# TensorE multiplies a constant into free PSUM banks while it waits, from the gated Mamba output to the router's products

## The chip, the core and the metric

The kernel runs as one program on one core of a Trainium2 chip. The metric is the device time of one execution in microseconds (us); the time before is the median of three runs. A profile of one further execution gives the trace. Engines are named as in the profile: PE is TensorE (PEld its weight loads), DVE is VectorE, ACT is ScalarE, POOL is GpSimd, SP is SyncE. TensorE has two clock levels here, 2.4 GHz (granted clock 1.00 in the rows) and 1.2 GHz (0.50).

## The reference

The input x has 1024 tokens (4 x 256) of 256 features. Four residual blocks follow one another:

```
x = x + mamba(ctx, layernorm(x))            # state-space scan, gated: y * silu(z)
x = x + bitlinear_ffn(layernorm(x))         # rms norm, 8-bit rounding, ternary weights, relu^2, again
x = x + layernorm(x) @ attention(ctx)^T     # attention weights come from ctx alone
x = x + moe(layernorm(x))                   # router logits, softmax, top 8 of 64 experts, silu(gate) * up, down
```

In the bit-linear layers each row is normed, scaled by 127 over its largest magnitude and rounded; the weights are rounded to -1, 0 and 1. The router is a product of the normed rows with a 256 x 64 matrix in float32.

## The kernel before, in words

The 1024 tokens are 8 tiles (t = 0 to 7) of 128 rows. Each engine has one instruction stream, written out by hand in order, and the streams meet only at semaphores: a wait holds back everything behind it on its engine. No planner sets the order.

The part that the change touches is the stream of TensorE from line 1197 to line 1291, in five stages.

**Gating.** After the last of 32 scan steps VectorE gates the Mamba output in two halves (gate_y, L542); TensorE transposes the gated tiles 0 to 3 and then 4 to 7 (L1200) into banks 0 to 3, and VectorE adds them to x (L607), takes statistics (L583), norms and scales (L623 to L634). ScalarE scales the rows (L982) and VectorE rounds them to q1 (L639).

**FFN.** `ffn_turn_in(g)` transposes half of q1 (L1209) into bank 6 or 7. `ffn_up(t)` multiplies a tile with the first weight (L1219: four products of 512 columns) into banks 0 and 1 or 2 and 3. ScalarE takes relu (L993), square (L997), the root for the tile before (L1002) and the sum of squares (L1005). POOL multiplies by a gain (`hg`, L412). VectorE takes the largest magnitude (`ffn_max`, L674) and quantizes (`ffn_quant`, L661 to L670, among them two passes over 128x1024, L665 and L670). `ffn_turn(t)` transposes the quantized tile (L1227) into bank 4 or 5, ScalarE copies it out (L1012), and `ffn_down(t)` multiplies it with the second weight (L1236) into bank 6 or 7; VectorE adds the result to x (L683). The loop over j issues on TensorE, for each j, up(j), turn(j-2) and down(j-3), with turn_in(1) ahead of up(2).

**Attention.** `turn_ln("at", ...)` transposes the normed tiles (L1252, norm at L598), two tiles to a bank, ScalarE copies each bank out (L1023), and `attend` multiplies with the attention weights (L1267, float32); VectorE adds (L702). The order is turn tiles 0 to 3, attend 0 and 1, turn 4 and 5, attend 2 and 3, turn 6 and 7, attend 4 to 7.

**Router.** The same with `turn_ln("ro", ...)` for tiles 0 to 3, `gate_logits` for them (L1283: float32 products of 64 columns), and again for tiles 4 to 7. A float32 product appears in the trace as two rows of L1267 or L1283, a transpose as one row. VectorE takes the largest logit (L721) after each half, and softmax, top 8 and the slots of the tokens follow (L722 to L818).

**Experts.** From about 299 us TensorE goes through 127 segments (L1334, L1353, L1362, L1371); gathers by POOL (L438) and the last sums end the kernel.

The five lines that set the order in the FFN:

```python
            ffn_turn_in(0)
            for j in range(NT + 3):
                if j == 2:
                    ffn_turn_in(1)
                for off, part_ in ((0, ffn_up), (-2, ffn_turn), (-3, ffn_down)):
```

Of the kernel before, what the change touches and what calls it, by code (L numbers as in the profile page):

```python
# [8 lines left out]
BF16 = mybir.dt.bfloat16  # L9
# [5 lines left out]
P = 128  # L15
# [23 lines left out]
def mamba_ffn_attention_moe(nc, a, out, xln_dram, y_dram):  # L39
# [12 lines left out]
    NT = T // P  # L52
# [14 lines left out]
    with ExitStack() as ctx:  # L67
        def sb(name, shape, dt=F32):
            return ctx.enter_context(nc.sbuf_tensor(name, shape, dt))

        def sem(name):
            return ctx.enter_context(nc.semaphore(name))
# [21 lines left out]
        small = sb("small", [P, 812])  # L94
        ps = ctx.enter_context(nc.psum_tensor("ps", [P, 8, 512], F32))

        def bank(i, n=1):
            return ps[:, i:i + n, :].rearrange("p a c -> p (a c)")
# [62 lines left out]
        s = {n: sem(n) for n in names}  # L161
# [58 lines left out]
        at = GATHERS * ROW  # L220
# [15 lines left out]
        def acc(t):  # L236

            return bank(t // 2)[:, (t % 2) * DM:(t % 2 + 1) * DM]

        def expert_of_segment(i):  # L240

            return E - 1 - (i - TK)
# [17 lines left out]
        def _(sp):  # L260
# [46 lines left out]
            def load_w2(i):  # L307
                if i < TK:
                    sp.load(expert_of[i % 2], te_row[0:1, i:i + 1])
                    at_ = sp.snap(expert_of[i % 2], min_val=0, max_val=(E - 1) * WB)  # L310
                    w2_rows = a["L1_ffn_w2"].rearrange("e p d -> (e p d)")[bass.ds(at_ * (I * H // WB), I * H)].rearrange("(p d) -> p d", p=I)
                else:
                    w2_rows = a["L1_ffn_w2"][expert_of_segment(i)]
                sp.dma_start(w2_buf[i % W2_RING][0:I, :], w2_rows).then_inc(w2_in[i % W2_RING], 16)
# [28 lines left out]
        @block.gpsimd  # L343
        def _(pool):
            st = Steps(pool, s["pool_chain"])
            st.add(pool.memset(ident[:], 0.0))
            st.add(pool.memset(identb[:], 0.0))
            st.add(pool.memset(sel, 0.0))
# [80 lines left out]
            for q, (t, k) in enumerate(pick_order):  # L429
                n = t * K + K - 1 - k  # L430
# [441 lines left out]
        def _(act):  # L872
# [182 lines left out]
            def copy_g(i):  # L1055
                if i >= TK:
                    act.load(tile_regs[i % 2], tau_row[0:1, expert_of_segment(i):expert_of_segment(i) + 1])
                    at_ = act.snap(tile_regs[i % 2], min_val=0, max_val=(TK - 1) * GT)
                    act.wait_ge(s["m_gT"], TK)
                    act.wait_ge(s["m_w"], TK)  # L1060
                    act.wait_ge(s["m_act"], i - 2)
                    act.copy(gs_buf[i % 3][:, 0:DM + 1], big[:, bass.ds(at_, DM + 1)]).then_inc(s["m_gs"], 1)  # L1062
# [20 lines left out]

        @block.tensor
        def _(pe):
            pe.wait_ge(s["consts"], 1)
            pe.wait_ge(loaded["ctx"], 16)
            for t in range(NT):
# [78 lines left out]
            for m in range(STEPS):  # L1167
                n, t = m % DS, m // 2
# [26 lines left out]
                    ins.then_inc(s["attT_ps"], 1)  # L1195

            for t in range(NT):
                pe.wait_ge(s["y_ready"], 1 + t // (NT // 2))
                for h in range(NH):
                    ins = pe.transpose(ps[:, t // 2, ((t % 2) * NH + h) * P:((t % 2) * NH + h + 1) * P], du[:, h, t * P:(t + 1) * P], ident[:])  # L1200
                if t % 2 == 1:
                    ins.then_inc(s["yT_ps"], 1)


            def ffn_turn_in(g):
                pe.wait_ge(s["q1"], g + 1)
                for t in range(NT // 2):
                    for k in range(KH):
                        ins = pe.transpose(bank(6 + g).bitcast(BF16)[:, (t * KH + k) * P:(t * KH + k + 1) * P], q1[:, g * (NT // 2) + t, k * P:(k + 1) * P], identb[:])  # L1209
                ins.then_inc(s["q1T_ps"], 1)  # L1210
# [9 lines left out]
                ins.then_inc(s["h_ps"], 1)  # L1220

            def ffn_turn(t):
                pe.wait_ge(s["q2"], t + 1)
                if t >= 2:
                    pe.wait_ge(s["q2T"], t - 1)
                for k in range(FK):
                    ins = pe.transpose(bank(4 + t % 2).bitcast(BF16)[:, k * P:(k + 1) * P], q2_buf[t % 2][:, k * P:(k + 1) * P], identb[:])  # L1227
                ins.then_inc(s["q2T_ps"], 1)

            def ffn_down(t):  # L1230
                pe.wait_ge(s["q2T"], t + 1)
                pe.wait_ge(s["q1T"], 2)
                if t >= 2:
                    pe.wait_ge(s["x2"], t - 1)
                for k in range(FK):
                    ins = pe.matmul(ps[:, 6 + t % 2, 0:DM], q2T_buf[t % 2][:, k, :], w2T[:, k, :], start=k == 0, stop=k == FK - 1)  # L1236
                ins.then_inc(s["o_ps"], 1)
# [6 lines that stand above are left out]
                    if 0 <= j + off < NT:  # L1244
                        part_(j + off)

            def turn_ln(name, tiles):

                for t in tiles:
                    pe.wait_ge(s[name + "_ln"], t + 1)  # L1250
                    for k in range(KH):
                        ins = pe.transpose(ps[:, t // 2, ((t % 2) * KH + k) * P:((t % 2) * KH + k + 1) * P], ln[:, t, k * P:(k + 1) * P], ident[:])  # L1252
                    if t % 2 == 1:
                        ins.then_inc(s[name + "_lnT_ps"], 1)


            def attend(tiles):
                for t in tiles:
# [9 lines left out]
                    ins.then_inc(s["at_ps"], 1)  # L1268

            turn_ln("at", range(4))  # L1270
            attend(range(2))
            turn_ln("at", range(4, 6))
            attend(range(2, 4))
            turn_ln("at", range(6, 8))
            attend(range(4, 8))


            def gate_logits(tiles):
                for t in tiles:
                    pe.wait_ge(s["ro_lnT"], t // 2 + 1)  # L1280
                    for k in range(KH):
                        at = (t % (NT // 2)) * E
                        ins = pe.matmul(ps[:, 4 + 3 * (t // (NT // 2)), at:at + E], lnT[:, t, k, :], wgate[:, k, :], start=k == 0, stop=k == KH - 1)  # L1283
                    if t % (NT // 2) == NT // 2 - 1:
                        ins.then_inc(s["logits"], 1)

            turn_ln("ro", range(4))
            pe.wait_ge(s["x3"], NT)
            gate_logits(range(4))
            turn_ln("ro", range(4, 8))  # L1290
            gate_logits(range(4, 8))

            def ranks(tiles):
# [46 lines left out]
            def up(i):  # L1340
                if i < TK:
                    at_ = pe.snap(expert_regs[i % 2], min_val=0, max_val=(E - 1) * WB)
                    pe.wait_ge(s["m_gT"], i + 1)
                else:
                    at_ = expert_of_segment(i) * WB
                    pe.wait_ge(s["m_gs"], i - TK + 1)
                if i >= 2:
                    pe.wait_ge(s["m_act"], i - 1)
                for k in range(KH):
                    tokens = gT_all[:, i, k * P:(k + 1) * P] if i < TK else gs_buf[i % 3][:, k * P:(k + 1) * P]  # L1350
                    weights = w13[:, k * I2:(E - 1) * WB + (k + 1) * I2]
                    weights = weights[:, bass.ds(at_, I2)] if i < TK else weights[:, at_:at_ + I2]
                    ins = pe.matmul(ps[:, 2 + i % 2, 0:I2], tokens, weights, start=k == 0, stop=k == KH - 1)  # L1353
                ins.then_inc(s["m_h"], 1)
                if i + 1 < TK:
                    load_expert(i + 1)
# [47 lines left out]
```

## Time and profile before

| What | Value |
|---|---|
| median of 3 runs | 520.47 us (518.55 to 521.56) |
| the profiled execution | 520.61 us |
| its span, first to last instruction | 518.8 us |
| mean granted TensorE clock | 0.850 |
| busy: PE, DVE, ACT, POOL | 352.8, 385.4, 271.1, 258.0 us |
| TensorE instructions: products, weight loads | 1731, 1734 |

The page gives the busy time of each engine over the whole span and over 40 equal slices of it, with the clock that TensorE was granted in each. The windows view gives the same for any stretch; the timeline lists instructions in order of time, with the idle time before a group and what ended it; the chain goes back from the last instruction through whatever released each step. Busy time of TensorE counts a product until its result has landed, so that groups of it overlap a little.

### The profile page before, as it was taken

What the parts mean: (1) busy time and instruction counts of PE and PEld (TensorE: products, weight loads), DVE (VectorE), ACT (ScalarE), POOL (GpSimd) and SP (SyncE); (2) the same over time, 40 slices, a digit from 0 to 9 for tenths busy, and PEclk for the clock granted to TensorE, in tenths of its full rate; (3) what the DMA queues carried; (4) which work ended last, traced back from release to release, by engine and by line L of the source; (5) the groups of instructions that cost most, each with busy time, mean ns of one, the idle gap of its engine ahead of it and who ended that gap; (6) DMA issues with size and microseconds to landing.
All of it is one profiled execution on the core that took longest, in us unless ns stands there. A gap on an engine that the chain in (4) does not pass through costs nothing.

```text
span 518.8 us, 8255 instructions
## 1 busy us (share of the span) xinstructions
PE 352.8 (68%) x1731; PEld 245.2 (47%) x1734; DVE 385.4 (74%) x1022; ACT 271.1 (52%) x641; POOL 258.0 (50%) x237
## 2 busy tenths in 40 slices
PE   5666576775877534548841299999999999998000
PEld 3223122322322212326741178888888998986000
DVE  3789698999999887989769756656564777667932
ACT  3859676675666139863227446555556555544000
POOL 6240788886899205530000477666631405465774
PEclk9878599999999855887755579999999999999555
DMA  8999999000000010000191169888875868788344
GB/s 239 298 326 312 384 388 340 0 2 0 0 1 0 2 40 0 1 1 0 54 313 39 51 189 288 266 252 270 250 244 169 246 219 256 223 283 271 89 125 121
DMA packets 62880, 84.98 MB, mean 164 GB/s; under 512 B 7578, under 2 KB 42098, under 8 KB 62834
## 3 DMA queue, kind: packets, MB, share of 16 engines
q1 hardware_dynamic: 56370, 65.57, 38.1%
q0 software_dynamic: 6464, 18.91, 13.2%
q8 instruction: 16, 0.26, 0.2%
q14 instruction: 30, 0.25, 0.1%
HBM read 48.67 MB, written 35.78 MB: 163 GB/s over the span
## 4 chain that ended last, share of the span: by engine, by line
PE 48%; DVE 20%; ACT 13%; issue 8%; DMA 5%; POOLq 2%; POOL 2%; SPq 1%; ACTq 0%; DVEq 0%
PE ps L1353 15%; PE ps L1371 10%; PE ps L1176 6%; ACT ps L937 3%; PE ps L1362 3%; PE ps L1334 3%; DVE big L556 2%; DMA wgate<-in_L_ffn_w_gate_dram 2%; POOLq L431 2%; DMA g<-in_L_ffn_w_dram 2%; ACT area L1041 2%; DVE big L477 2%; DVE big L568 2%; ACT w L945 2%; PE ps L1157 2%
## 5 line engine op out<-in xcount | busy, mean ns | idle before, releaser
L425 POOL DMA_INDIRECT area<-y_dram,g x64 | 61.3, 957 | 69.9 <-DVE g L789 40.1
L438 POOL DMA_INDIRECT w<-y_dram,g x64 | 60.5, 945 | 69.5 <-PE ps L1353 42.5
L393 POOL TENSOR_TENSOR big<-w,big 128x1024 f32<-128x1024 f32 x32 | 75.2, 2351 | 27.6 <-DVE big L522 21.5
L556 DVE TENSOR_TENSOR_SCAN big<-ps,big 128x1024 f32<-128x1024 f32 x32 | 73.0, 2280 | 3.1 <-ACT ps L937 2.8
L1176 PE MATMUL ps<-big,ident 128*128 128x512 f32 x128 | 63.5, 620 | 2.6 <-POOL big L380 1.5
L1371 PE MATMUL ps<-g,area 96*128 96x256 f32 x202 | 61.7, 387 | 0.7 <-DMA g<-in_L_ffn_w_dram 0.7
L1353 PE MATMUL ps<-w,big 128*128 x256 | 53.5, 333 | 0.0
L1353 PE MATMUL ps<-w,area 128*128 128x192 f32 x252 | 52.0, 328 | 0.4 <-ACT area L1062 0.3
L839 DVE SCALAR_TENSOR_TENSOR area<-ps,big,area 128x96 f32<-128x96 f32 x64 | 20.3, 318 | 40.4 <-ACT area L1068 38.2
L1068 ACT ACTIVATE area<-ps 128x96 f32<-128x96 f32 x127 | 31.7, 250 | 29.7 <-PE ps L1353 28.8
L1353 PEld LDWEIGHTS ps<-w,area 128*128 128x128 f32 x252 | 43.9, 189 | 5.6 <-ACT area L1062 2.5
L937 ACT ACTIVATE ps<-big,small 128x510 f32<-128x510 f32 x64 | 41.6, 685 | 1.7 <-DVE big L556 1.7
L1353 PEld LDWEIGHTS ps<-w,big 128*128 128x128 f32 x256 | 41.4, 195 | 0.2
L1157 PE MATMUL ps<-g,small 96*128 96x512 bf16 x64 | 25.6, 405 | 19.5 <-DVE big L568 16.1
L839 DVE SCALAR_TENSOR_TENSOR area<-ps,area 128x96 f32<-128x96 f32 x63 | 20.0, 318 | 24.8 <-ACT area L1068 24.7
L1062 ACT COPY area<-big 128x257 f32 x63 | 25.7, 408 | 24.0 <-DVE area L839 15.2
L412 POOL TENSOR_TENSOR big<-big,g 128x1024 f32<-128x1024 f32 x8 | 18.8, 2350 | 38.5 <-ACT big L997 37.0
L1075 ACT COPY area<-ps 128x256 f32<-128x256 f32 x64 | 23.8, 372 | 23.9 <-PE ps L1371 23.9
L1362 PE MATMUL ps<-ident,area 128*96 128x128 f32 x127 | 35.0, 276 | 1.4 <-issue 0.7
L1176 PEld LDWEIGHTS ps<-big,ident 128*128 128x128 f32 x128 | 24.9, 199 | 23.0 <-issue 16.5
L846 DVE COPY area<-ps 96x128 f32<-96x128 f32 x127 | 35.5, 279 | 0.1
L1371 PEld LDWEIGHTS ps<-g,area 96*128 96x128 f32 x202 | 30.4, 191 | 4.7 <-DMA g<-in_L_ffn_w_dram 1.4
(258 smaller groups left out, 750.7 us busy)
## 6 DMA issues: line engine op xcount, KB each, us to landing
y_dram<-w SPq DMA_DIRECT2D x2, 8192.0 KB, 34.6
y_dram<-area SPq DMA_DIRECT2D x64, 256.0 KB, 3.5
w<-in_L_ffn_w_dram SPq DMA_DIRECT2D x16, 768.0 KB, 9.6
g<-in_L_ffn_w_dram SPq DMA_DIRECT2D x101, 96.0 KB
ctxT<-in_L_ffn_w_dram SPq DMA_DIRECT2D x26, 96.0 KB
area<-in_L_ffn_w_dram SPq DMA_DIRECT2D x2, 1024.0 KB, 10.6
xt<-in_x_dram SPq DMA_DIRECT2D x1, 1024.0 KB, 5.8
y_dram<-area SPq DMA_DIRECT2D x1, 1024.0 KB, 5.5
```

The lines of the kernel that those rows point to most:

```text
L393: pool.tensor_tensor(pair(lb[2 + m % 2]), bsb[m % 2].unsqueeze(1).broadcast_to([P, NH, 512]), du[:, :, 512 * c:512 * c + 512], ALU.mult).t ...
L425: pool.indirect_dma_start(g_buf[j % GATHERS], None, rows, bass.IndirectOffsetOnAxis(ap=idx[:, j:j + 1], axis=0)).then_inc(gathered[j % GAT ...
L438: pool.indirect_dma_start(picks[q], None, y_dram, bass.IndirectOffsetOnAxis(ap=slot[:, n:n + 1], axis=0)).then_inc(picked[t], 16)
L556: v.tensor_tensor_scan(lb[4 + m % 2], bank(2 * (m % 2), 2), lb[2 + m % 2], 0.0, ALU.mult, ALU.add).then_inc(s["scan"], 1)
L839: v.scalar_tensor_tensor(out=act_buf[i % 2], in0=ps[:, 2 + i % 2, I:I2], scalar=gT_all[:, i, DM:DM + 1] if i < TK else gs_buf[i % 3][:, DM ...
L846: v.tensor_copy(actT_buf[i % 2][0:I, :], ps[0:I, 4 + i % 2, 0:P]).then_inc(s["m_actT"], 1)
L937: act.activation(bank(2 * (m % 2) + h).rearrange("p (b l) -> p b l", l=L)[:, :, 1:L], delta[:, h, 512 * c:512 * c + 512].rearrange("p (b l ...
L1157: pe.matmul(bank(at), sel[:, row + m % DS:row + m % DS + 1].broadcast_to([96, P]), bcs[:, c * 512:(c + 1) * 512], start=True, stop=True).t ...
L1176: ins = pe.matmul(bank(4 + h), ident[:], lb[6 + m % 2][:, 512 * h:512 * h + 512], start=n == 0, stop=n == DS - 1)
L1353: ins = pe.matmul(ps[:, 2 + i % 2, 0:I2], tokens, weights, start=k == 0, stop=k == KH - 1)
L1362: pe.transpose(ps[0:I, 4 + i % 2, 0:P], act_buf[i % 2], ident[:]).then_inc(s["m_aT"], 1)
L1371: pe.matmul(ps[:, 6 + i % 2, 0:H], actT_buf[i % 2][0:I, :], w2_buf[i % W2_RING][0:I, :], start=True, stop=True).then_inc(s["m_y_ps"], 1)
```

## The change

One more value of the small tile, a bfloat16 1.0 in each partition (`warm`), is set by POOL at the start. A helper `keep_warm(at, n)` issues n products of this value, read with step 0 as a 128x128 weight and as 512 columns, into bank `at`; nothing reads the result. It is called 31 times with 95 products in all: 3 ahead of the second half of the gated transposes, 6 and 2 ahead of the two `ffn_turn_in`, 3 ahead of each `ffn_turn`, 2 ahead of each `ffn_down`, 4 ahead of every second tile in `turn_ln` (for attention and for the router), and 3 ahead of every second tile in `gate_logits`. In `ffn_turn` and `ffn_down` the wait for the data is moved behind these products, and the waits that free the bank stay or come ahead of them. In `turn_ln` a wait that frees the bank is added.

```diff
+        warm = small[:, 150:151].bitcast(BF16)[:, 0:1]
...
             st = Steps(pool, s["pool_chain"])
+            st.add(pool.memset(warm, 1.0))
             st.add(pool.memset(ident[:], 0.0))
...
         def _(pe):
+            def keep_warm(at, n):
+
+                for _ in range(n):
+                    pe.matmul(bank(at), warm.broadcast_to([P, P]), warm.broadcast_to([P, 512]), start=True, stop=True)
+
...
             for t in range(NT):
+                if t == NT // 2:
+                    keep_warm(2, 3)
                 pe.wait_ge(s["y_ready"], 1 + t // (NT // 2))
...
             def ffn_turn_in(g):
+                keep_warm(6 + g, 6 if g == 0 else 2)
                 pe.wait_ge(s["q1"], g + 1)
...
             def ffn_turn(t):
-                pe.wait_ge(s["q2"], t + 1)
                 if t >= 2:
                     pe.wait_ge(s["q2T"], t - 1)
+                keep_warm(4 + t % 2, 3)
+                pe.wait_ge(s["q2"], t + 1)
...
             def ffn_down(t):
-                pe.wait_ge(s["q2T"], t + 1)
                 pe.wait_ge(s["q1T"], 2)
                 if t >= 2:
                     pe.wait_ge(s["x2"], t - 1)
+                keep_warm(6 + t % 2, 2)
+                pe.wait_ge(s["q2T"], t + 1)
...
             def turn_ln(name, tiles):
 
                 for t in tiles:
+                    if t % 2 == 0:
+                        if name == "at":
+                            pe.wait_ge(s["h_relu"], NT)
+                        else:
+                            pe.wait_ge(s["at_lnT"], NT // 2)
+                        keep_warm(t // 2, 4)
                     pe.wait_ge(s[name + "_ln"], t + 1)
...
             def gate_logits(tiles):
                 for t in tiles:
+                    if t % 2 == 0:
+                        keep_warm(6, 3)
                     pe.wait_ge(s["ro_lnT"], t // 2 + 1)
```

## Rows read from the trace of the kernel before

**Rows 1.** The page: its head, and the granted clock in 40 slices.

```profile
span 518.8 us, 8255 instructions
...

```

**Rows 2.** Windows of some stretches: busy time and instructions by engine, granted clock, DMA.

```profile
200.00:206.00 6.00, 2.74 (x12) 1.27 (x12) 5.65 (x17) 4.99 (x9) 3.60 (x2) 0.52 0.00 0
...
240.00:251.00 11.00, 10.04 (x56) 8.09 (x53) 9.94 (x37) 2.66 (x6) 0.00 (x0) 1.00 0.00 0
...
253.50:254.00 0.50, 0.50 (x4) 0.22 (x3) 0.34 (x4) 0.35 (x1) 0.00 (x0) 0.53 0.00 0
...
254.00:263.00 9.00, 8.85 (x41) 8.43 (x40) 2.52 (x8) 3.56 (x6) 0.00 (x0) 0.50 0.64 187
...
305.00:475.00 170.00, 167.54 (x987) 147.22 (x986) 107.56 (x487) 95.72 (x312) 86.51 (x92) 1.00 0.79 247
```

**Rows 3.** Waits of TensorE from 170 to 265 us: total, times, longest.

```profile
PE ps L1227 <- DVE big L670: 13.7, 7, 4.0
PE ps L1209 <- DVE big L639: 12.5, 2, 8.8
...
PE ps L1252 <- DVE area L598: 2.1, 2, 1.7
```

**Rows 4.** The chain that ended last, attention and router: start, duration, what.

```profile
237.15 1.05 PE ps L1227 x8
...
246.87 0.44 PE ps L1252 x4
247.31 3.47 PE ps L1267 x16
...
252.47 1.61 PE ps L1252 x8
...
259.35 3.51 PE ps L1283 x16
```

**Rows 5.** Timeline of the start: POOL's last memset, TensorE's first products.

```profile
1.31 0.12 POOL L350 MEMSET area<- 128x24 f32 x1
...
5.31 1.94 PE L1089 MATMUL ps<-ident,big 128*128 128x128 f32 x8 [5.31 <-DMA big<-in_ctx_dram]
```

**Rows 6.** Line L1219: duration of one product, least, median and largest, in ns.

```profile
L1219 PE MATMUL ps<-w,big x29: 379/631/635, 190.4 to 226.1; 128*128 128x512 bf16 x29
```

**Rows 7.** Timeline of TensorE in the FFN: start, duration, line, count, idle before.

```profile
206.60 0.62 PE L1227 MATMUL ps<-identb,big 128*128 128x128 bf16 x8 [1.15 <-DVE big L670]
207.06 1.04 PE L1236 MATMUL ps<-w,big 128*128 128x256 bf16 x8
...
211.58 0.62 PE L1227 MATMUL ps<-identb,big 128*128 128x128 bf16 x8 [2.62 <-DVE big L670]
...
213.22 1.92 PE L1219 MATMUL ps<-w,big 128*128 128x512 bf16 x4
...
217.62 1.03 PE L1236 MATMUL ps<-w,big 128*128 128x256 bf16 x8 [1.15 <-DVE xt L683]
218.50 1.03 PE L1219 MATMUL ps<-w,big 128*128 128x512 bf16 x4
...
223.13 1.86 PE L1236 MATMUL ps<-w,big 128*128 128x256 bf16 x8 [1.24 <-DVE xt L683]
```

**Rows 8.** Timeline of ScalarE in the FFN: the relu that follows `ffn_up`.

```profile
209.67 1.12 ACT L993 ACTIVATE big<-ps,small 128x1024 f32<-128x1024 f32 x1
...
215.18 1.11 ACT L993 ACTIVATE big<-ps,small 128x1024 f32<-128x1024 f32 x1 [1.23 <-PE ps L1219]
...
219.56 1.11 ACT L993 ACTIVATE big<-ps,small 128x1024 f32<-128x1024 f32 x1
...
226.57 1.11 ACT L993 ACTIVATE big<-ps,small 128x1024 f32<-128x1024 f32 x1 [2.72 <-PE ps L1219]
```

**Rows 9.** Line L665 of VectorE: duration of one, least, median and largest, in ns.

```profile
L665 DVE TENSOR_SCALAR big<-big,small x8: 753/1195/1966, 200.9 to 235.5; 128x1024 f32<-128x1024 f32 x8
```

## The prediction

> **What bounds the kernel now.** I read the page first: the span is 518.8 us, and the granted clock of TensorE is at the low level in several of 40 slices, mostly in the second fifth and the middle [rows 1]. The windows say where. In the FFN the clock changes back and forth, and VectorE, not TensorE, is the busy engine: 5.65 of 6.0 us against 2.74 [rows 2]. In the attention stage TensorE is busy 10.04 of 11 us at 1.00. In the router it is busy 8.85 of 9 us at 0.50: the one stage where TensorE is both the bound and slow. The clock fell at 253.5 to 254, behind a wait that reached 1.7 us [rows 2, 3]. From 305 to 475 us TensorE is busy 167.5 of 170 us, so what the stages ahead win or lose reaches the end whole. The waits show where TensorE has room: 13.7 us in seven waits of `ffn_turn` on the quantized tile, 12.5 us in two waits of `ffn_turn_in`, and only 2.1 us in `turn_ln` [rows 3]. The chain through attention and router runs almost wholly over TensorE [rows 4]. The reader should see two kinds of stage: in the FFN a filler product can be hidden, and there is little for a faster clock to win; in attention and router the clock matters, and a filler pushes the work behind it.
>
> **What one filler costs.** It has the form of a product of L1219, 512 bfloat16 columns. Four of those take 1.03 us at 2.4 GHz, the single one at least 379 ns: (1.03 - 0.379) / 3 = 0.217 us apart. At 1.2 GHz it is (1.92 - 0.631) / 3 = 0.43 us [rows 6, 7]. Step 0 in the operands has no row of its own for the columns; I take the same price. The ends are 0.217 and 0.43.
>
> **The start.** One memset of a column on POOL, far ahead of the first product, which waits until 5.31 us for a load: nothing. If that cover were gone it would be one short memset, 0.12 us [rows 5].
>
> **Gating and turn_in: 11 fillers, nothing.** They issue as soon as TensorE arrives, not just ahead of the data. Behind them stand waits of 8.8 and 3.7 us [rows 3], against 6 x 0.43 = 2.6 and 2 x 0.43 = 0.9 us, so they are hidden; and after the six there are still some 6 us of idle time, longer than the 1.7 us after which the clock fell in the router, so L1209 and the first `ffn_up` stay slow. The other end is that the clock is up there: four groups of about 1 us on the chain would take half or a little more, a gain of 1.6 us by estimate from L1227's 1.05 against 0.62 [rows 4, 7] and from L1219's 1.92 against 1.03 [rows 7].
>
> **ffn_turn: 24 fillers, nothing.** Three take 0.65 us, or 1.28 at the low clock, under waits of 13.7 / 7 = 2 us on average [rows 3]. The sixth tile has no such wait; behind its turn there is a long one (4.0 us, the longest), which takes the delay up. The swapped waits hold nothing: the copy that frees the bank is two tiles old.
>
> **ffn_down: 16 fillers, and what the clock gives.** These two stand between turn and down, behind which `ffn_up` waits, and ScalarE's relu waits for that. At 2.4 GHz turn to down is 0.46 us and down to relu 219.56 - 217.62 = 1.94 us [rows 7, 8]; the filler adds 0.43. Pass by pass: the one from 206.60 ends in a relu that names no wait for TensorE (209.67): nothing. From 211.58 to 215.18 it is 3.60 us; it becomes 0.46 + 0.43 + 1.94 = 2.83, a gain of 0.77. From 217.62 the clock was up already: a loss of 0.43. From 223.13 to 226.57 it is 3.44 and becomes 2.37: a gain of 1.07. Together -1.4 us. VectorE is busy 94% of this time and will not start early each time; I take **-1.0**, with ends at 0 and at -3.5. That end is from L665 on VectorE, whose eight instructions have a median of 1195 ns and a least of 753 [rows 9]: 8 x 0.44 = 3.5 if every one came to the least, should the work beside it move away.
>
> **Attention: 16 fillers and the last two downs, +1.6.** From the last turn (237.15) to the end of L1267 (247.31 + 3.47 = 250.78) it is 13.63 us [rows 4]. After the change TensorE has no wait left there: turn 0.46, two downs of 218.50 - 217.62 = 0.88, 4 + 16 fillers at 0.217 = 4.34, 16 transposes at 0.44 / 4 = 0.11, 32 rows of L1267 at 3.47 / 16 = 0.217. That is 0.46 + 1.76 + 4.34 + 1.76 + 6.94 = 15.26 us. The clock was at 1.00 here already, so the fillers win only in the turn and the downs. The added waits (for the last relu, and in the router for the last copy of the attention) are long over.
>
> **Router: 28 fillers, +0.3.** From 250.78 to 259.35 + 3.51 = 262.86 it is 12.08 us. The first four fillers (0.87) hide in the 1.69 us until the first normed tile (252.47). Then, at 2.4 GHz: 24 fillers 5.21, 16 transposes 1.76, 32 rows of L1283, and a tail of 0.16 (0.379 - 0.217). L1283 has no row at this clock: it takes 3.51 / 16 = 0.22 now, as much as a transpose does (1.61 / 8 = 0.20), and the transpose goes to 0.11; I take 0.11, so 3.52. Ends: 0.22 (nothing won, +3.5) and half of 0.11 (-1.8). Sum 1.69 + 5.21 + 1.76 + 3.52 + 0.16 = 12.34. The clock wins 5 us and the fillers spend them.
>
> **The sum** is -1.0 + 1.6 + 0.3 = +0.9 us against the profiled execution, 520.61 us (its span and 1.8 us around it), which lies 0.14 above the median of the runs. So **521.5 us**: no change that can be measured. I count 0.5% (2.6 us) as what a measurement of this kernel can tell from no change; the three runs before lie 3.0 us apart.
>
> The Trainium skill, "TensorE: Matmul & The Clock Gate", Part 1, speaks against the whole change: for modelling, it puts the penalty of warming up at under 1% of a typical span. That would cap the gain at 5.2 us, an estimate from that page, against 50 fillers on the path (10.9 us), and the sum would be about 526. The rows do not bear the cap out: the router alone has 10.4 us of TensorE work at the low clock, and the FFN more.
>
> **The rivals.**
>
> *Little comes back (slower).* The fillers on the path are 6 in three passes, 20 in attention, 24 in the router: 10.9 us. If L1283 does not quicken, because its 64 columns are not what takes the time, the router costs +3.8 instead of +0.3; if VectorE takes up the passes as well, FFN gives 0. Then 520.6 + 1.6 + 3.8 = 526.0. For it: L1283 with 64 columns takes as long as a transpose with 128, so something else than columns sets it. Against: that something took part in the transposes as well, and they do quicken. It decides as soon as L1283 stays above 0.19 us a row. The page named above comes to the same time by another way. Chance 0.16.
>
> *The clock does not rise (the change does not do what it says).* Nothing in the trace shows that a product of a constant counts as work for the clock. Then the router keeps 0.50: 1.69 + 24 x 0.43 + 10.39 = 22.4 us instead of 12.1, and with +1.6 from attention the time is 532. Against: L1219 and L1236, of the same kind, precede each rise in the FFN. Chance 0.06.
>
> *The FFN wins more (faster).* The clock stays up from the gating on (-1.6) and L665 comes off its collisions for two thirds of what it can (-2.3): 517.6. For it: the low clock covers the stage up to 206 us (0.52 [rows 2]). Against: the six idle microseconds above, and that L665 is held by other engines, whose work does not shrink. Chance 0.11.
>
> **How the numbers follow.** The forecast, fillers paid out of the clock's gain, has 0.67; within it the unknown phase of the clock and of L665 moves the time by about 2.5 us either way, and a small part passes 0.5% to the slow side. So faster 0.11, same 0.64, slower 0.25. The range from 518.5 to 526.0 takes in the forecast and the first rival and leaves out the second and most of the third.
>
> **What would show it.** Right: granted clock 1.00 from about 206 us to the last logit; L1283 near 0.11 us a row; TensorE busy without a gap from the last turn to the last logit; attention longer by 1.6 us; relu earlier by under 1 us in two passes; L1209 still near 1.03 us. Wrong: a clock of 0.50 in the router, L1283 near 0.2, a quantized tile of the FFN that comes over 3 us earlier, or a stage from 263 us on whose length changes by more than 1 us.

## The result, and the profile after

The changed kernel takes **521.1 us** (median of 20 runs, 518.75 to 524.77) against 519.89 us before (20 runs, 514.5 to 521.56). The ratio is 1.0045, with a 95% interval of 1.0024 to 1.0067. The forecast was 521.5 us. Its "no change that can be measured" holds only by the mark of 0.5% that the prediction set: the middle of the interval lies within it, the upper end a little outside, and all of it is on the slow side, so that the kernel is slower, by little but clear of the noise. The profiled execution took 521.33 us, its span 519.6 us.

The page's clock line of the kernel before, which its group lacks [rows 1]:

```profile
PEclk9878599999999855887755579999999999999555
```

The page of the changed kernel: its head, and the granted clock in 40 slices.

```profile
span 519.6 us, 8433 instructions
...
PEclk9778599999899975998985569999999999999555
```

One digit is 13 us. The 17th to the 21st, from 208 to 272 us, were 8, 8, 7, 7, 5 and are 9, 9, 8, 9, 8: the clock did come up. The time did not come down. The windows of the changed kernel (us; busy time and instructions of PE, PEld, DVE, ACT, POOL; granted clock; DMA share; GB/s) say why:

```profile
200.00:206.00 6.00, 4.28 (x18) 1.95 (x17) 5.63 (x14) 5.38 (x10) 3.66 (x2) 0.50 0.00 0
...
240.00:251.00 11.00, 10.95 (x64) 8.22 (x63) 7.95 (x27) 2.44 (x5) 0.00 (x0) 1.00 0.00 1
...
254.00:263.00 9.00, 8.12 (x54) 5.61 (x53) 5.01 (x20) 1.89 (x5) 0.18 (x1) 1.00 0.27 86
...
305.00:475.00 170.00, 166.97 (x993) 148.79 (x992) 107.91 (x490) 96.16 (x313) 88.86 (x95) 0.99 0.81 250
```

Against [rows 2]: up to 206 us the clock did not rise (0.50, for 0.52); the router went from 0.50 to 1.00; attention was at 1.00 already, and there TensorE now has no gap left (10.95 of 11 us), which in that stage means that it does work that it need not do; the experts are where they were, with TensorE busy throughout. The chain that ended last, through these two stages (start, duration, what), shows the new work on the path:

```profile
236.76 1.28 PE ps L1092 x3
238.04 0.77 PE ps L1239 x8
...
242.74 0.87 PE ps L1092 x4
243.60 0.44 PE ps L1271 x4
244.04 1.73 PE ps L1286 x8
...
250.11 3.47 PE ps L1286 x16
...
255.27 0.76 PE ps L1271 x4
256.03 0.87 PE ps L1092 x4
256.90 0.44 PE ps L1271 x4
257.34 0.65 PE ps L1092 x3
257.99 0.84 PE ps L1304 x8
...
265.07 0.85 PE ps L1304 x8
```

L1092 is the filler (`keep_warm`). L1239, L1249, L1271, L1286, L1304 and L1230 are the turn, the down, the transposes of `turn_ln`, the attention product, the router product and `ffn_up`, which were L1227, L1236, L1252, L1267, L1283 and L1219 before. VectorE's and ScalarE's lines moved by 3. Four fillers stand for 0.87 us each time, 0.217 us apiece. A router row went from 3.51 / 16 = 0.22 us [rows 4] to 0.84 / 8 = 0.105 us.

I cut both spans at the same events: the first turn, the last turn, the end of the last attention product, the end of the last logit, the first turn of the experts, the end of their last product.

| stretch (us) | before | after | difference |
|---|---|---|---|
| start to first turn | 202.71 | 204.60 | +1.89 |
| FFN: to the last turn | 34.44 | 33.24 | -1.20 |
| attention: to the end of its last product | 13.63 | 15.74 | +2.11 |
| router: to the last logit | 12.07 | 12.33 | +0.26 |
| to the first turn of the experts | 36.56 | 36.48 | -0.08 |
| experts | 178.45 | 176.61 | -1.84 |
| rest | 40.94 | 40.60 | -0.34 |
| span | 518.8 | 519.6 | +0.8 |

The changed stages make **+1.17 us**. The first row is not the change's: from the first gated transposes to the first turn it is 27.85 us before and 27.84 after, so the 1.89 us lie ahead of every filler, and a second profile of the unchanged kernel (below) moved that point by 1.06 us. In the sixth row nothing was changed either; what shortens it by 1.84 us is not shown. Over the 13 profiles of this document it lies between 176.6 and 180.0 us, and twice the unchanged kernel gave 178.3 to 178.5.

### The profile page after: what moved, and what is told of

It is laid out like the page before. It is cut to its first block, busy times and chain, and to the rows that moved or that the text cites. A ratio compares the mean times of both kernels' runs of the same rounds, so it can differ in the third digit from the quotient of the medians.

```text
span 519.6 us, 8433 instructions
## 1 busy us (share of the span) xinstructions
PE 363.6 (70%) x1822; PEld 249.2 (48%) x1829; DVE 384.9 (74%) x1022; ACT 271.3 (52%) x641; POOL 257.7 (50%) x238
## 4 chain that ended last, share of the span: by engine, by line
PE 49%; DVE 20%; ACT 12%; issue 8%; DMA 5%; POOLq 2%; POOL 2%; SPq 1%; ACTq 0%; DVEq 0%
PE ps L1374 15%; PE ps L1392 10%; PE ps L1184 6%; ACT ps L940 3%; PE ps L1355 3%; PE ps L1383 3%; DVE big L559 2%; PE ps L1092 2%; DMA g<-in_L_ffn_w_dram 2%; DMA wgate<-in_L_ffn_w_gate_dram 2%; POOLq L434 2%; ACT area L1044 2%; DVE big L480 2%; DVE big L571 2%; PE ps L1165 2%
## 5 line engine op out<-in xcount | busy, mean ns | idle before, releaser
L415 POOL TENSOR_TENSOR big<-big,g 128x1024 f32<-128x1024 f32 x8 | 18.8, 2352 | 36.6 <-ACT big L1000 35.1
```

## The experiments

The ratio is always to the kernel before, run on the same chip beside it. All variants compute the whole of the reference; they differ in how many of the constant's products they issue, and where. The profiled executions, cut in the same way (us):

| run | products left | FFN | attention | router |
|---|---|---|---|---|
| before | none | 34.44 | 13.63 | 12.07 |
| after | 95 | 33.24 | 15.74 | 12.33 |
| e1_ffn_only | gating, FFN | 33.26 | 13.53 | 8.31 |
| e2_no_attention | all but attention's 16 | 33.25 | 13.55 | 12.33 |
| e3_no_router | all but the router's 28 | 34.59 | 15.41 | 12.01 |
| e4_router_only | the router's 28 | 34.59 | 13.60 | 12.33 |
| e5_router_head | 7 ahead of the router | 34.59 | 13.60 | 8.31 |
| e6_turn_and_head | 3 a turn, 7 ahead of the router | 34.68 | 13.65 | 8.31 |
| e7_experts_only | 30 ahead of the experts | 34.83 | 13.94 | 8.31 |
| e8_attention_double | as after, attention 32 | 33.31 | 19.16 | 12.33 |
| e9_ffn_and_head | gating, FFN, 7 ahead of the router | 33.23 | 13.58 | 8.31 |
| e10_gating_long | as e9, `ffn_turn_in` 34 and 10 | 34.20 | 13.21 | 8.32 |
| e11_before_again | none | 34.44 | 13.63 | 12.08 |

**The attention's 16: left out, doubled, and left out with the router's.**

```diff
-                        keep_warm(t // 2, 4)
+                        keep_warm(t // 2, ((0, 0, 0, 0) if name == "at" else (4, 4, 4, 4))[t // 2])
```

> The changed kernel without the 16 constant products of the attention stage. Theory: attention from the last turn to the last product 15.7 us becomes 12.5 to 13 (16 x 0.217 = 3.5 less, some waits back), FFN and router as in the changed kernel; the whole 2.5 to 3 us below the changed kernel and 0.5 to 1.5 below the kernel before. Rival (these products are what keeps the clock up for the router): router at 0.50 in part, and the whole not below the changed kernel.

518.84 us, ratio 1.0004 (0.997 to 1.0038): attention falls back from 15.74 to 13.55 us, and nothing else of the changed stages moves. That is 2.19 us, less than the 16 x 0.217 = 3.47 that the fillers took, and attention stays above the 12.5 to 13 us that were expected: without them TensorE waits again, 0.33 us for ScalarE's copy and 0.51 us for the norm. So a part of these 16 had covered waits.

```diff
-                        keep_warm(t // 2, 4)
+                        keep_warm(t // 2, ((8, 8, 8, 8) if name == "at" else (4, 4, 4, 4))[t // 2])
```

> The changed kernel with 8 instead of 4 products in each of the four groups of the attention stage. Theory (on the path, 0.217 us each): attention 16 x 0.217 = 3.5 us longer, 19.0 to 19.3 us, and the whole 3.5 us above the changed kernel. Rival (they lie in waits): within 1 us of the changed kernel.

524.47 us, ratio 1.0097 (1.0062 to 1.0133). The chain of waits of this kernel, in attention (start, duration, what):

```profile
240.27 1.75 PE ps L1092 x8
...
242.45 1.75 PE ps L1092 x8
...
246.42 1.69 PE ps L1092 x7
...
250.28 1.75 PE ps L1092 x8
```

The stage grows by 19.16 - 15.74 = 3.42 us, where 16 x 0.217 is 3.47. Each of these further 16 stands on the path at its full price, since no wait is left to cover it, and step 0 in its operands makes it no cheaper.

```diff
-                        keep_warm(t // 2, 4)
+                        keep_warm(t // 2, 0)
...
-                        keep_warm(6, 3)
+                        keep_warm(6, 0)
```

> Only the 51 constant products of gating and FFN are kept; those of attention and router (44) are gone. Theory (fillers on the path cost 0.217 us each and the clock gives back about as much): FFN up to the last turn 1.1 us shorter as in the changed kernel, attention back near 13.6 us, router at 0.50 and 12.1 us with L1304 at 0.22 us a row; the whole 1.0 to 1.5 us below the kernel before. Rival (little comes back: the FFN does not win): FFN as long as before, the whole 0 to +1 us.

517.73 us, ratio 0.9972 (0.994 to 1.0004). Attention is short as expected. The surprise is the router: without a single filler in it, it took 8.31 us instead of 12.07.

**The router's: left out alone, alone, and only at its head.**

```diff
-                        keep_warm(t // 2, 4)
+                        keep_warm(t // 2, 4 if name == "at" else 0)
...
-                        keep_warm(6, 3)
+                        keep_warm(6, 0)
```

> The changed kernel without the 28 constant products of the router. Theory: the clock falls early in the router, L1304 takes 0.22 us a row and the router 12.1 us as before; FFN and attention as in the changed kernel (-1.1 and +2.0); the whole within 0.5 us of the changed kernel. Rival (the clock stays up without them, so that they are pure cost): router 8 to 9 us and the whole 3 to 4 us below the changed kernel.

518.49 us, ratio 0.9983 (0.995 to 1.0015). In the profile the router took 12.01 us, with the clock at 0.50 from about 257 us on, behind the first eight transposes. The FFN missed its expectation: it took 34.59 us, no less than before, although all of its fillers were issued. The clock fell inside it, as the windows from 230 to 235 us show, first of the changed kernel, then of this one:

```profile
230.00:235.00 5.00, 3.01 (x23) 1.75 (x22) 4.69 (x14) 2.13 (x4) 1.26 (x1) 1.00 0.00 0
230.00:235.00 5.00, 4.18 (x17) 2.29 (x18) 4.62 (x13) 1.54 (x4) 1.68 (x1) 0.50 0.00 0
```

That execution had the lowest granted clock of its twelve (0.852; the others 0.869 to 0.875) and was among the longest (521.55 us), so that neither its router nor its FFN need be those of the rest. It does show that the fillers do not hold the clock in the FFN every time.

```diff
-                    keep_warm(2, 3)
...
-                keep_warm(6 + g, 6 if g == 0 else 2)
...
-                keep_warm(4 + t % 2, 3)
...
-                keep_warm(6 + t % 2, 2)
...
-                        keep_warm(t // 2, 4)
+                        keep_warm(t // 2, 0 if name == "at" else 4)
```

> Only the 28 constant products of the router. Theory: FFN and attention as before, router at 1.00, L1304 at 0.11 us a row and 12.3 us long, 0.2 to 0.5 us above the kernel before. Rival (the products do not hold the clock alone, it was held by the warm stages ahead): the router at 0.50 in part or whole, 3 to 10 us above the kernel before.

520.19 us, ratio 1.0011 (0.998 to 1.0042): the router at 12.33 us again, for 12.07 before.

The next kernel is the same with the router's 28 replaced by 7, all ahead of its first tile:

```diff
-                        keep_warm(t // 2, 0 if name == "at" else 4)
+                        keep_warm(t // 2, 0 if name == "at" else (7, 0, 0, 0)[t // 2])
...
-                        keep_warm(6, 3)
```

> The kernel before with 7 constant products only, at the head of the router, in the wait of 1.7 to 1.8 us for the first normed tile (7 x 0.217 = 1.5 us, hidden). In the run without router products that was profiled at 1.00 the router took 8.8 us from the last attention product to the last logit, in the others 12.1. Theory A (the clock falls because of that wait): it stays at 1.00, L1304 at 0.11 us a row, router 8.8 us, the whole 2.5 to 3.5 us below the kernel before. Rival B (the router's own transposes and 64-column products do not keep the clock up, with or without the wait): the clock falls inside the router, 10 to 12 us, the whole 0 to 1.5 us below.

516.62 us, ratio **0.9958 (0.9933 to 0.9983)**. The recorded 8.8 us is a slip: by the cut of the table that router is 8.31 us. The timeline of TensorE in this kernel (start, duration, line, count, idle time before; the first row shows six of the seven fillers, one is missing from the trace):

```profile
252.74 1.48 PE L1092 MATMUL ps<-small 128*128 128x512 bf16 x6
254.39 1.41 PE L1271 MATMUL ps<-ident,area 128*128 128x128 f32 x8 [0.17 <-DVE area L601]
255.91 1.97 PE L1304 MATMUL ps<-wgate,area 128*128 128x64 f32 x16
257.72 1.04 PE L1271 MATMUL ps<-ident,area 128*128 128x128 f32 x8
259.00 2.00 PE L1304 MATMUL ps<-wgate,area 128*128 128x64 f32 x16 [0.24 <-ACT area L1026]
```

The seven lie in the wait of 1.7 us [rows 3], of which 0.17 is left, and cost nothing. Behind them the router's own transposes and products stay at the high level to the end of the stage with no filler between them. Behind the seven, the other 21 of the change's 28 hold up a clock that holds without them: 12.33 - 8.31 = 4.02 us, and the two medians lie 520.19 - 516.62 = 3.57 us apart.

**FFN: fillers ahead of the turns alone**, with the router's 7.

```diff
-                    keep_warm(2, 3)
...
-                keep_warm(6 + g, 6 if g == 0 else 2)
...
-                keep_warm(6 + t % 2, 2)
...
-                        keep_warm(t // 2, 4)
+                        keep_warm(t // 2, 0 if name == "at" else (7, 0, 0, 0)[t // 2])
...
-                        keep_warm(6, 3)
```

> The 7 products at the head of the router and the 24 ahead of the FFN's turns, all in waits; none ahead of the downs, in the attention stage or between the router's products. Theory: FFN 1 to 2 us shorter than before (the clock without the 2 products on the path of each down), attention 13.3 to 13.6 us, router as in the run with the 7 alone; the whole 3 to 5 us below the kernel before if that router is short, 1 to 2 if it is not. Rival (without the products ahead of the downs the clock falls in the FFN as before): FFN within 0.5 us of before.

518.46 us, ratio 0.9975 (0.9954 to 0.9997), short of the 3 to 5 us that were expected. FFN is 34.68 us, no shorter than before: the downs that follow VectorE's residual are slow again (L1249 1.87 at 222.91 and 234.22). In this profile, then, the 1.2 us of the FFN are gone with the two products between turn and down. That these two are the cause is not shown: of the seven profiles with all of the FFN's fillers five have 33.23 to 33.31 us, but e3 has 34.59 and e10 34.20. Why the median is 1.84 us above that of the kernel with the seven alone, whose stages took as long, is open.

**Fillers ahead of the experts, and nowhere else.** All of the change's calls are out.

```diff
+            keep_warm(2, 30)
             pe.wait_ge(s["lev"], 1)
```

> The kernel before with 30 constant products only, into bank 2, in the wait of 7 us ahead of the experts (from 291 us on); none in the stages of the change. Theory (a filler wins where it hides and the work behind it starts slow): the clock is up when the experts start, their first 5 us of work at 0.50 take 2.5 less, the whole 2 to 3 us below the kernel before. Rival (the wait after them is long enough for the clock to fall again): within 0.5 us of before.

519.5 us, ratio 1.0007 (0.9977 to 1.0037). The gain that was expected did not come. The windows of this kernel:

```profile
254.00:263.00 9.00, 6.04 (x48) 5.15 (x47) 5.90 (x26) 4.46 (x8) 0.00 (x0) 1.00 0.50 141
310.00:330.00 20.00, 17.78 (x112) 15.64 (x111) 11.40 (x63) 11.02 (x38) 14.13 (x15) 1.00 0.92 284
```

and its waits of TensorE from 295 to 335 us (total, times, longest):

```profile
PE ps L1393 <- DMA g<-in_L_ffn_w_dram: 2.2, 2, 1.5
```

The experts do start at the high level, but the 30 fillers outlast the wait: the data is there at 295.32 us (VectorE's L815), and the product that needs it starts at 296.06, so that the stretch ahead of the experts takes 37.04 instead of 36.56 us. TensorE then waits 2.2 us for transfers of the experts' weights; from 310 to 330 us it is busy for 17.78 us, where the kernel before is for 19.87 in one profile and 18.89 in the other (e11). How much of the missing gain this explains is not shown. The first line is the other finding. Up to 263 us TensorE gets the same products here as in the kernel before (its waits stand in the order of the change), and the router ran at 1.00 and took 8.31 us.

**The best version, and one step further.**

```diff
-                        keep_warm(t // 2, 4)
+                        keep_warm(t // 2, ((0, 0, 0, 0) if name == "at" else (7, 0, 0, 0))[t // 2])
...
-                        keep_warm(6, 3)
+                        keep_warm(6, (0, 0, 0, 0)[t // 2])
```

> The 51 constant products of gating and FFN as in the change, and 7 at the head of the router in its wait; none in the attention stage and none between the router's products. Theory (a product wins only where it hides or where the clock it keeps is worth more than it takes): FFN from the first to the last turn 33.2 to 33.3 us against 34.4 before, attention 13.5, router 8.3 us; the whole 4 to 5 us below the kernel before, 5 to 6 below the changed kernel. Rival (the clock in the router is left to chance even so): router 12.0 in some runs, the whole 1.5 to 3 us below the kernel before, with times up to 520.

**515.47 us** (513.96 to 517.76), ratio **0.9927 (0.9902 to 0.9952)**: faster than both kernels. It keeps the FFN's 1.2 us, pays nothing in attention, and takes 3.76 us in the router. That is 5.0 us by stages, of which the medians show 4.2. A part may be lost in the experts, which take 179.99 us here for 178.45: the waits of TensorE for transfers from 293 to 480 us, in the kernel before and here (total, times, longest), grew from 0.7 to 4.8 us.

```profile
PE ps L1371 <- DMA g<-in_L_ffn_w_dram: 0.7, 2, 0.5
...
PE ps L1392 <- DMA g<-in_L_ffn_w_dram: 2.6, 4, 1.2
PE ps L1392 <- DMA ctxT<-in_L_ffn_w_dram: 2.2, 2, 1.2
```

So the prediction's "reaches the end whole" is not shown for time that is won.

The same with 34 and 10 fillers in `ffn_turn_in` instead of 6 and 2, to fill the six idle microseconds that the prediction had left:

```diff
-                keep_warm(6 + g, 6 if g == 0 else 2)
+                keep_warm(6 + g, 34 if g == 0 else 10)
```

> As the run with FFN and head, but 34 and 10 instead of 6 and 2 products ahead of the two halves of the quantized input, so that they reach close to the data (34 x 0.217 = 7.4 us in a wait of 8.8; 10 x 0.217 = 2.2 in one of 3.7). Theory (those products of the change end too early): L1220 takes 0.6 instead of 1.03 us and the first products behind it half, the stage from the second add to the first turn 1 to 1.6 us shorter, the whole 1 to 1.6 us below the run with FFN and head. Rival (VectorE bounds that stage): the whole within 0.5 us of it.

515.52 us, ratio 0.9942 (0.9909 to 0.9975): no better. The clock did come up: the timelines of TensorE have L1220 at 0.62 us where it was 1.03. But from the first gated transposes to the first turn it took 29.41 us, against 27.86 in the version before. The timeline of VectorE and POOL in that version (e9):

```profile
195.48 0.17 DVE L634 TENSOR_SCALAR small<-small 128x4 f32<-128x4 f32 x1
...
197.62 1.41 DVE L642 TENSOR_SCALAR big<-big 128x1024 bf16<-128x1024 f32 x1 [1.63 <-ACT big L985]
...
202.84 0.86 DVE L668 TENSOR_SCALAR big<-big,small 128x1024 f32<-128x1024 f32 x1
...
196.12 2.35 POOL L415 TENSOR_TENSOR big<-big,g 128x1024 f32<-128x1024 f32 x1 [20.34 <-ACT big L1000]
200.80 2.36 POOL L415 TENSOR_TENSOR big<-big,g 128x1024 f32<-128x1024 f32 x1 [2.32 <-ACT big L1000]
```

and in the one with the long run of fillers (e10):

```profile
192.96 2.15 DVE L634 TENSOR_SCALAR small<-small 128x4 f32<-128x4 f32 x1
...
197.08 0.69 DVE L642 TENSOR_SCALAR big<-big 128x1024 bf16<-128x1024 f32 x1 [1.63 <-ACT big L985]
...
201.20 1.95 DVE L668 TENSOR_SCALAR big<-big,small 128x1024 f32<-128x1024 f32 x1
...
192.75 2.34 POOL L415 TENSOR_TENSOR big<-big,g 128x1024 f32<-128x1024 f32 x1 [19.08 <-ACT big L1000]
200.25 2.35 POOL L415 TENSOR_TENSOR big<-big,g 128x1024 f32<-128x1024 f32 x1 [5.16 <-ACT big L1000]
```

Counted from the first gated transposes (176.75 us in e9, 174.64 in e10), the faster products let POOL start 1.26 us earlier. Its first L415 now lies over L634 instead of L642, and its second over most of L668, which in e9 began only when that L415 was almost done. Worked out: +1.98 (L634) - 0.72 (L642) + 1.09 (L668) - 2 x 0.41 (VectorE gets the transposed tile earlier behind L1220, 0.66 against 1.07 us) = +1.53, of 29.41 - 27.86 = 1.55. What the clock gave, VectorE lost, in this profile. It is not a typical one: at 518.5 us it lies 3 us above its median, and its FFN is 0.97 us longer than that of e9, though the medians are the same. What the other executions lost is not shown.

**The kernel before, unchanged, once more.** This shows what two executions of one program differ by.

> The kernel before once more, unchanged, one look. If the clock in its router is a matter of chance, the router takes either 12.0 us at 0.50 or 8.3 at 1.00 here; if it is fixed by the program, 12.0 as in the first trace, to 0.1 us.

522.45 us; router 12.08 us, again at 0.50; FFN 34.44, the same to 0.01; first turn at 203.77 instead of 202.71 us, and from the gated transposes to there 27.85 again. So gating, attention and router repeat to 0.02 us, and what lies ahead of them shifts by 1 us. The FFN does not repeat in this sense: from 215 to 225 us its clock was 0.84 in the first profile and 0.50 in this one, its passes (from one turn to the next) differ by up to 1.15 us, and only their sum is the same; whether by chance is open.

## Why the prediction was right

Right in the number and in the mechanism: in attention and router the fillers spent what the clock gave. Three of its terms were off by some tenths. That -1.0 for the FFN came near is luck in part: two errors cancel in it, as shown below.

- *A filler is 0.217 us on the path*: shown, by the doubled attention (3.42 for 3.47 us). Where it stood in a stage with small waits it cost less: leaving the 16 out gave back 2.19.
- *Gating and turn_in, 0*: shown. 27.85 and 27.84 us. L1220 stays at 1.03 to 1.04 us, as the windows say with 0.50 up to 206 us.
- *ffn_turn, 0*: wrong in one place. At the last tile the three fillers ran at the low clock (236.76, 1.28 us for the three, in the chain above) and ended behind the quantized tile, which VectorE had ready at 236.48 + 0.69 = 237.17 us; the turn began at 237.84. That is +0.62 us, in the very case for which the prediction had priced the fillers at 1.28 us and found them covered by "2 us on average". The average hid the tile with the least room. VectorE's row:

```profile
236.48 0.69 DVE L673 TENSOR_SCALAR big<-big 128x1024 bf16<-128x1024 f32 x1
```

- *FFN, -1.0*: -1.20. Turn to turn, the last four passes changed by -0.77, +0.50, -1.56 and +0.62. The first three were predicted as -0.77, +0.43 and -1.07. The starts of ScalarE's relu show these terms (timeline of ScalarE in the changed kernel; start, duration, line, idle before):

```profile
216.31 1.11 ACT L996 ACTIVATE big<-ps,small 128x1024 f32<-128x1024 f32 x1 [0.46 <-PE ps L1230]
...
221.90 1.11 ACT L996 ACTIVATE big<-ps,small 128x1024 f32<-128x1024 f32 x1 [1.31 <-PE ps L1230]
226.63 1.11 ACT L996 ACTIVATE big<-ps,small 128x1024 f32<-128x1024 f32 x1 [0.45 <-PE ps L1230]
```

  with the turn, or the fillers ahead of the down, in the timeline of TensorE:

```profile
213.48 0.62 PE L1239 MATMUL ps<-identb,big 128*128 128x128 bf16 x8 [1.53 <-DVE big L673]
...
219.53 0.59 PE L1092 MATMUL ps<-small 128*128 128x512 bf16 x2 [1.24 <-DVE xt L686]
...
224.26 0.59 PE L1092 MATMUL ps<-small 128*128 128x512 bf16 x2 [1.25 <-DVE xt L686]
```

  216.31 - 213.48 = 2.83 us (predicted 2.83), 221.90 - 219.53 = 2.37 (predicted 0.43 above 1.94, so 2.37), 226.63 - 224.26 = 2.37 (predicted 2.37). The further 0.5 of the pass with -1.56 goes with VectorE: its eight L668 (L665 before) sum to 10.10 us after and 10.64 before, of which that pass has 0.98 instead of 1.95. The prediction had taken off 0.4 because VectorE would not start early each time. The three passes gave -1.83 instead of the -1.41 worked out, so more and not less, and the late turn took 0.62 back. Nor is the gain sure: it is absent in the profile of e3, which has the same fillers.
- *Attention and the last downs, +1.6*: +2.11. The failed step is "turn 0.46": the last turn still ran at the low clock and took 0.97 us, 0.51 more. From the first attention filler on it is 253.58 - 241.43 = 12.15 us, for 3.47 + 1.76 + 6.94 = 12.17 predicted.
- *Router, +0.3*: +0.26; 12.33 us for 12.34. The choice of half of 0.22 for a row, the least certain one, was right: 0.105.

Of the rivals, *little comes back* decided on L1304 staying above 0.19 us and falls with 0.105; *the clock does not rise* falls with 1.00 in the router; *the FFN wins more* falls with 0.50 up to 206 us, and in the profile of e10, with the clock up there, nothing of it reached the first turn.

Two of the signs that the prediction named did not come as written. The clock was not at 1.00 from 206 us to the last logit: it was at 0.53 from 235 to 238 us, which is the slow last turn above. And of the signs of being wrong one came: the experts, behind 263 us, changed by 1.84 us. The runs do not tie that to the fillers (176.6 to 180.0 us over all profiles).

One reading in the prediction was too simple: that the router before "is" at 0.50. Without a filler it came out at 12.07, 12.08 and 12.01 us in three profiles (before, e11, e3) and at 8.31 in two (e1, e7). The change replaces that by 12.33, in all four profiles that have the 28. This is a possible reason why the runs differ by more than the profiles: the means of the 20 and 20 are 519.45 and 521.48 us, +2.0 for +1.17 of the changed stages. How often the router of the kernel before is short, no run here tells. An estimate, which takes for granted that e5's router is short every time: e5 is 0.42% or 2.2 us better than before, of 3.76 if that were never short, which gives 4 in 10, and by the interval anything from 1 in 10 to 8 in 10. The granted clocks beside the experiments do not settle it: 62 of 87 executions of the kernel before have 0.831 to 0.838 and a median of 519.9 us, 25 have 0.842 to 0.852 and 517.2 us, but the two profiles lie one in each group (0.833 and 0.850), with a long router in both.

The rule of the Trainium skill that was weighed is that the ramp costs under 1% of a typical span ("TensorE: Matmul & The Clock Gate", Part 1). The runs agree with it roughly in size, but not as a cap. The best version here, e9, won 0.73%. But the 526 us that the prediction drew from the rule did not come: the clock gave the router 10.39 - 5.45 = 4.94 us of its own work (5.45 is the sum of the transposes and products in the chain after) and the FFN 1.2 more, together 1.2% of the span.

## What to carry to other kernels

A product that only keeps the clock up belongs into a wait that is longer than it, and nowhere else: here 7 in one wait of 1.7 us gave 3.8 us in the profile and 2.2 over the runs, while 37 more, most of them put between products that kept TensorE busy anyway, cost 6.2 us (2.19 in attention, 4.02 in the router). Take the room for it from the shortest of the waits of that line, not from their average, and at the price of the low clock. And where a stage can run at either clock, take more than one profile, of the kernel before and of the changed one, before a gain is counted.

## What was not expected of the hardware

- After the same wait, the same code ran at either level. Before and in e11 TensorE stood still for 1.7 us, worked on at 1.00 and fell to 0.50 within or just behind the first eight transposes (0.53 from 253.5 to 254 us [rows 2]); after 1.8 us it fell in e3 as well, but in e1 and e7 it kept 1.00 to the last logit. What decides between the two is open; all four kernels with 7 fillers in that wait kept 1.00 in their profiles.
- Transposes and products of 64 columns did not bring the clock back in the 9 us of the router at 0.50 [rows 2], and did not lose it in the 6.5 us at 1.00 (e5).
- An instruction of VectorE on 4 columns took 2.15 us instead of 0.17 (L634 in e10): it began 0.21 us after POOL's L415 and ended at 195.11, with it (195.09). In e9, though, L665 and L667, on one column, took 0.21 and 0.22 us under an L415 (200.80 to 203.16), so not every small one is held. Why is open.
